# One engine's round loop written out: the tensor engine's part of a four-layer graph network

**Profiler page.** One profiled execution on the slowest core, in us unless ns is written; L12 is line 12 of the kernel. 1 busy time (PEld: TensorE's weight loads), 2 busy tenths in 40 slices (PEclk: granted clock), 3 DMA queues, 4 the chain that ended last, 5 costly groups with the idle time before them and its releaser, 6 DMA issues.

```text
span 2016.9 us, 27720 instructions
## 1 busy us (share of the span) xinstructions
PE 1857.0 (92%) x9419; PEld 1446.4 (72%) x9419; DVE 1470.6 (73%) x3054; ACT 1354.4 (67%) x2689; POOL 924.1 (46%) x1009
## 2 busy tenths in 40 slices
PE   3999998899998999889998899989999899999997
PEld 2767776777767778577785777858778577776775
DVE  6786678666887677866678667786677766778766
ACT  1756677476775767657685667856678567686666
POOL 2354444344453453634436344463444534445444
PEclk6999999999999999999999999999999999999999
DMA  2000001000010000100000000100001000000000
GB/s 70 21 1 1 1 1 43 2 1 1 1 42 2 1 1 6 37 2 1 1 17 27 2 1 1 43 1 2 1 1 43 1 1 1 1 22 1 1 1 22
DMA packets 13525, 21.46 MB, mean 11 GB/s; under 512 B 2720, under 2 KB 5024, under 8 KB 13216
## 3 DMA queue, kind: packets, MB, share of 16 engines
q1 hardware_dynamic: 10768, 18.68, 2.7%
q10 hardware_dynamic: 2576, 0.53, 0.1%
HBM read 10.82 MB, written 8.39 MB: 10 GB/s over the span
## 4 chain that ended last, share of the span: by engine, by line
PE 67%; DVE 12%; issue 8%; POOL 7%; ACT 6%; DMA 0%; POOLq 0%; DVEq 0%; ACTq 0%; SPq 0%
PE psA L1068 7%; PE psA L1069 7%; PE psA L1098 7%; PE psB L895 5%; PE psB L896 5%; PE psB L897 5%; PE psA L890 5%; PE psA L895 4%; PE psA L897 3%; PE psA L896 3%; PE psB L966 3%; PE psA L966 3%; DVE E L762 2%; PE psA L993 2%; PE psB L1091 2%
## 5 line engine op out<-in xcount | busy, mean ns | idle before, releaser
L439 POOL TENSOR_TENSOR S<-S,H 128x512 f32<-128x512 f32 x160 | 225.5, 1409 | 448.9 <-ACT S L582 448.9
L1068 PE MATMUL psA<-adjT_hi,nh_hi 128*128 128x512 f32 x640 | 266.6, 417 | 9.4 <-ACT H L568 9.4
L480 ACT ACTIVATE X<-X,shift,rstd 128x128 f32<-128x128 f32 x512 | 210.4, 501 | 90.2 <-POOL shift L410 89.0
L1069 PE MATMUL psA<-adjT_hi,nh_lo 128*128 128x512 f32 x640 | 253.1, 395 | 0.0
L434 POOL TENSOR_TENSOR xT_lo<-H,xT_hi 128x512 fp32r<-128x512 f32 x160 | 219.2, 1382 | 69.6 <-ACT xT_hi L590 37.6
L850 DVE SCALAR_TENSOR_TENSOR E<-E 128x512 f32<-128x512 f32 x160 | 180.8, 1130 | 59.3 <-ACT E L586 56.2
L845 DVE SCALAR_TENSOR_TENSOR E<-E,H 128x512 f32<-128x512 f32 x160 | 126.3, 790 | 115.1 <-ACT E L576 114.7
L405 POOL TENSOR_TENSOR neg_mean<-zero_cols,mv 128x4 f32<-128x4 f32 x128 | 28.4, 222 | 346.3 <-DVE mv L705 345.0
L688 DVE TENSOR_TENSOR gT_lo<-psA,gT_hi 128x512 fp32r<-128x512 f32 x160 | 108.8, 688 | 94.1 <-ACT gT_hi L572 94.1
L1098 PE MATMUL psA<-E,u5T 128*128 128x512 f32 x320 | 164.4, 595 | 3.2 <-DVE E L845 3.2
L580 ACT ACTIVATE E<-psB,z_bias 128x512 f32<-128x512 f32 x160 | 110.2, 689 | 78.3 <-PE psB L1092 77.2
(11 more groups left out here) (226 smaller groups left out, 5349.1 us busy)
## 6 DMA issues: line engine op xcount, KB each, us to landing
xin<-in_x SPq DMA_DIRECT2D x32, 256.0 KB, 3.0
out<-X SPq DMA_DIRECT2D x32, 256.0 KB, 2.0
E<-in_adj SPq DMA_DIRECT2D x1, 1024.0 KB, 5.9
E<-in_L_gnn_w_w SPq DMA_DIRECT2D x3, 128.0 KB, 6.8
E<-in_L_gnn_weight SPq DMA_DIRECT2D x1, 192.0 KB, 6.4
E<-in_L_gnn_u_w SPq DMA_DIRECT2D x2, 64.0 KB, 6.6
Wm_sb<-in_L_gnn_Wm ACTq DMA_DIRECT2D x1, 128.0 KB, 6.2
E<-in_L_gnn_q SPq DMA_DIRECT2D x1, 64.0 KB, 5.6
```

The lines of the kernel that those rows point to most:

```text
L439: nc.gpsimd.tensor_tensor(kept[s], kept[s], H[s][:, :], ALU.mult).then_inc(pool_done[s], 1)
L480: last = nc.scalar.activation(X[s][:, t, :], X[s][:, t, :], ACT.Identity, scale=rstd[s][:, t:t + 1], bias=shift[s][:, t:t + 1])
L1068: nc.tensor.matmul(psA[s][:, :], hi, adjT_hi[:, m, :], start=(m == 0), stop=False)
L1069: last = nc.tensor.matmul(psA[s][:, :], lo, adjT_hi[:, m, :], start=False, stop=(exact and m == TILES - 1))
```

**Timings so far.**

| | us |
|---|---|
| median of 3 executions | 2019.74 |
| lowest and highest | 2018.72, 2021.35 |
| the profiled execution | 2019.12 |
| its span, first to last instruction | 2016.9 |
| PE busy in the span | 1857.0 (92%) |
| DVE busy | 1470.6 (73%) |
| ACT busy | 1354.4 (67%) |
| POOL busy | 924.1 (46%) |

**Task.**

```
x = layernorm(x + L0(x, adj))   # exp(8*tanh(x q (x k)^T / ..)) * adj, rows divided by their sum, times x v
x = layernorm(x + L1(x, adj))   # gated edges sigmoid(a_tgt + a_src + be) * mask, aggregation, two linear maps with elu
x = layernorm(x + L2(x, adj))   # Chebyshev graph convolution: I, L, 2LL-I, three weights, relu
x = layernorm(x + L3(x, adj))   # five steps of a gated recurrent update:
    # m = adj h ; z = sig(m Wz + h U3) ; r = sig(m Wr + h U3) ; hv = tanh(m Wh + (r*h) U5) ; h = (1-z) h + z hv
```

**Patch.** The `Fori` of the PE program becomes a Python loop. The stages of rounds 1 to 7 are written out one behind the other, in both branches of the `If`; `r` is a number in all of them. The loops of ACT, DVE and POOL stay.

```diff
                 run("tensor", stages, 0, first=True)
-                with pe.Fori(1, ROUNDS) as r:
+                for r in range(1, ROUNDS):
                     run("tensor", stages, r)
                 run("tensor", stages, ROUNDS, last=True)
```

**Predicted.** PE, busy 92% of the span, was taken as the bound. Jumps 26.2 us less 3.3 given back, others 0, made 22.9 us off 2019.12: 1996.2, rounded to 1996.5 us as runs' median lies 0.6 higher; range 1989 to 2001.

**Effect.** Change in run time: -1.1%.

| | us |
|---|---|
| before, median of 4 executions beside it | 2020.16 (2018.72 to 2021.35) |
| changed, median of 4 executions | 1996.39 (1993.16 to 2000.42) |
| ratio of the times | 0.9885, 95% interval 0.987 to 0.990 |
| changed, the profiled execution | 1993.16, span 1990.9 |

The forecast was 1996.5 us, 1989 to 2001. The changed kernel was timed on two more occasions as the measure beside experiments: 1999.04 us (1995.19 to 2000.68) and 1999.33 us (1996.25 to 2000.19), with ratios of 0.9886 and 0.9887 to the kernel before. All 13 executions together have a median of 1998.2 us. The ratio is steady; the single executions spread over 7 us. The kernel before spread over 2.6 us in the four beside the first timing, over 5.6 us in 16 on the second occasion and over 8.0 us in eight on the third, so its executions scatter as widely.

A forecast was written before the change was run, and what follows sets the result against it.

The forecast's parts named there:

- twelve waits with cause "issue": PE's waits ahead of L895, six on psA and six on psB, 29.5 us, read as its loop's six jumps back.
- The sum: Total of all terms for the whole kernel: 26.2 - 3.3 + 0 + 0 = 22.9 us less.
- What a jump costs: PE's loop: distance with a jump less without, 61.18 - 56.82 = 4.36 us each, 26.2 us for six.
- T to "ident,H": PE's x2 transposes of slots 0 and 1 to first transposes of new h: forecast 56.6 to 56.9 us every pass.
- What is given back: Aggregation matmuls L993 in layer 1 at the lower clock: 1.1 us in half of six passes, 3.3 us lost.
- Register steps: PE's 45 steps a pass, 32 ns each: taken as 0 gain, bound 10 us, 2 given to the range.
- Other engines: Loops of DVE, ACT and POOL still jump; DVE's is hidden in an existing wait: taken as 0.
- Instruction fetch of the straight program: PE's written-out code fetches about as much as the loop, without new "issue" waits: taken as 0.
- Rival C: PE's jump costs only its branch instruction, the pauses stay: 0.5 us gain, 2018.6 us, chance 0.03.

The follow-up runs named there:

- e7_head: Kernel before, PE's loop kept, with its first instruction loaded at the start of an instruction block: 2010.28 us, ratio 0.9945.
- e3_pairs: Kernel before with two rounds per pass of PE's loop and round 7 written out, so two jumps back instead of six: 2003.32 us, ratio 0.9917.
- e1_hint: Kernel before, PE's loop and six jumps kept, with a prefetch hint for the jump back at the top of each pass: 1998.98 us, ratio 0.9896.
- c1_after: The changed kernel unaltered, timed and traced once more: 1999.04 us.
- c2_after: The changed kernel unaltered, timed beside the run with added dummy matmuls: 1999.33 us, ratio 0.9887.
- w1_warm: Changed kernel with ten more dummy matmuls a round on PE, ahead of three waits in the thin part of layer 1: 1993.87 us, ratio 0.986.
- e2_regs: Changed kernel, rounds still written out, but the round's number comes from a register, so waits take register values again: 1996.35 us, ratio 0.988.
- e8_others: Kernel before with the loops of ACT, DVE and POOL written out and PE's loop kept: 2019.50 us, ratio 0.999.
- e4_all: Changed kernel with the loops of ACT, DVE and POOL written out as well: 1997.30 us, ratio 0.988.
- e6_turn: Kernel before with PE's cut moved from cheb01 to m1 of slot 0, in the middle of the recurrent steps: 2017.32 us, ratio 0.9974.

**Why the prediction was right.**

**Where the time was.** The twelve waits with cause "issue" were the six jumps: they are gone with the jumps, one of each pair by `e7_head`, cut to two pairs by `e3_pairs`, and gone with the jumps still there in `e1_hint`.

**The sum and the number.** The terms as they stand in the prediction give 2019.12 - 22.9 + 0.6 = 1996.8 us and not 1996.5; this changes nothing. That the first median, 1996.39, lies 0.1 us from the forecast is luck, since the executions spread over 7 us. The gain is the sounder measure: 23.8, 22.3 and 23.1 us on the three occasions, against the 22.9 of the sum.

**What a jump costs.** Measured as a distance, not as a sum of pauses, it was put at 26.2 us for six. T to "ident,H" of the changed kernel is 56.40, 56.82, 56.84, 56.40, 56.87 and 56.84 us in passes 2 to 7, on the mean 56.70 against 61.18: 6 x 4.5 = 26.9 us. In the two later traces it is 26.0 us. Adding up "issue" would have given 29.5 us, and left out the clock; two errors of opposite sign, neither small.

**What is given back.** I put it at 3.3 us, half of six passes with 1.1 us. The first trace has 26.9 - 25.7 = 1.2 us, and one such pass in six; the traces of `c1_after` and `c2_after` have 3.7 and 3.4 us, with three in six each. The estimate of one half was as good as its basis allowed. It explains a part of the spread: between the first trace and that of `c1_after`, 5.0 us apart, 3.4 us lie in passes 2 to 7, 1.1 in pass 1 and 0.7 ahead of it. `w1_warm` fits the mechanism: with PE's idle time ahead of these matmuls filled, none of them ran at the lower clock. It is one trace, and why the slow stretch comes in one pass and not in the next is open.

**Register steps: 0.** Right, by `e2_regs`. The bound of 10 us that I kept for them, of which 2 went into the range, was not needed.

**Other engines: 0.** Right: writing their loops out gave nothing in `e8_others` beyond 0 to 0.2%, and 1.7 us, less than the spread, in `e4_all` (1997.30 against 1999.04 on the same occasion). DVE's wait is still 2.92 us.

**Instruction fetch of the straight program: 0.** Right: no wait with cause "issue" in the rounds, and fewer packets. What I hadn't seen is that the loop fetched more than the straight code, not as much: some three packets a jump (with the target announced, one: 82 in all).

**Rival C** (a branch costs what the instruction costs) had some truth in it that the prediction missed. A taken branch did cost 0.34 us once its target was announced. The 3.3 us belong to the absent block, not to the branch.

**Left open.** T to "ident,H" takes 56.40 us in some passes and 56.84 in others, with or without loops on the other engines; I have no cause for that. The forecast of 56.6 to 56.9 us in every pass was too narrow on both sides: besides the 56.40 there are passes with 57.3 (pass 2 of `c2_after`), and there a stretch at clock 0.50 lies just behind T. Why the spread of `e2_regs` was only 1.3 us over four executions, where the changed kernel has 4 to 7 us, wasn't followed up either; four executions may be too few to say that they differ.

**What to carry to other kernels.**

When an engine near full has waits with the cause "issue", count them against the jumps of its loop, and price a jump by the same distance in the program passed with and without it: here 1.7 us of each first pause were there anyway, and the lower clock behind the pauses is not in them. Before writing rounds out, try announcing the jump's target: here it gave nearly the same time from a program a quarter as long. The jumps of DVE, ACT and POOL cost nothing that could be measured, and DVE's lies where it waits 2.92 us for ACT anyway; so look at an engine's idle time when you choose its cut.

**What the runs showed of the hardware.**

- A taken branch of PE's loop took 3.3 to 3.9 us, and a second pause of 1.6 to 2.3 us came three matmuls later in the kernel before, but not when the loop's head was at the start of a block. With the target announced the branch took 0.34 us.
- PE works off what its sequencer has already issued while the branch stands: 1.5 us of matmuls in `e6_turn`.
- The granted clock is as much part of the price as the pause: 16 matmuls took 6.86 us at 0.54 and 3.01 us at 1.00. With single idle pieces of PE of 0.7 to 1.0 us just ahead of it, the aggregation ran at the lower clock in some passes of `c1_after` and not in others. With ten dummy matmuls a round in those pieces it didn't in the one trace taken, and the median was 5.5 us lower.
- Stretches at clock 0.50 fall at other places in each execution; one on the aggregation makes the pass 1.1 us longer, one just behind T makes T to "ident,H" 0.5 us longer.
